# Loading the late expert tiles in separate steps, and a spread and a sum between the pieces of a tile

## The diff under test

Rows get four buffers for three, and are asked for three tiles ahead. The three weights of an expert are asked for separately, each as soon as the product that last read its buffer is done, and each has a semaphore of its own. On TensorE the two pieces of a tile's step are divided, and the spread of C and the sum stand between them. On ScalarE the preparation of the next batches moves behind the tile's copies.

```diff
-        NX, NY = 3, 4
+        NX, NY = 4, 4
...
-            def load_tile(i):
+            def load_weights(i, k, free, landed):
+
                 if i >= 2:
-                    sp.wait_ge(t_out, i - 1)
+                    sp.wait_ge(free, i - 1)
                 e = sp.value_load(ffn.tile_expert[0:1, EARLY + i:EARLY + i + 1], min_val=0, max_val=E - 1)
-                for w, w_dram in zip(tw[i % 2], ffn.weights):
-                    sp.dma_start(w[:, :, :], w_dram[bass.ds(e, 1)].rearrange("a (c p) f -> p (a c) f", p=P)).then_inc(t_weights[i % 2], 16)
+                sp.dma_start(tw[i % 2][k][:, :, :],
+                             ffn.weights[k][bass.ds(e, 1)].rearrange("a (c p) f -> p (a c) f", p=P)).then_inc(landed[i % 2], 16)
+
+            def load_first(i):
+                load_weights(i, 0, t_gate, t_gate_in)
+                load_weights(i, 1, t_up, t_raise_in)
+
+            def load_rows(i):
                 if i >= NX:
                     sp.wait_ge(t_turned, i - NX + 1)
                     sp.wait_ge(t_read, i - NX + 1)
...
+            for i in range(NX - 1):
+                load_rows(i)
+            load_first(0)
             for i in range(LATE):
-                load_tile(i)
+                if i + 1 < LATE:
+                    load_first(i + 1)
+                load_weights(i, 2, t_out, t_lower_in)
+                if i + NX - 1 < LATE:
+                    load_rows(i + NX - 1)
...
-                    between(n, b, par, nxt, more, norm, plain)
                     if g % 2 == 1:
                         if 0 <= (g - 5) // 2 < LATE:
                             hidden_out((g - 5) // 2)
...
+                    between(n, b, par, nxt, more, norm, plain)
...
             def gate(i):
-                pe.wait_ge(t_weights[i % 2], 48 * (i // 2 + 1))
+                pe.wait_ge(t_gate_in[i % 2], 16 * (i // 2 + 1))
...
+            def expert_first(g):
+
+                i = g // 2
+                if g % 2 == 0 and 1 <= i <= LATE:
+                    turn_hidden(i - 1)
+                if g % 2 and i < LATE:
+                    raise_(i)
+
+            def expert_second(g):
+
+                i = g // 2
+                if g % 2 == 0 and i < LATE:
+                    gate(i)
+                if g % 2 and 1 <= i <= LATE:
+                    lower(i - 1)
+                if g % 2 and i + 1 < LATE:
+                    turn_x(i + 1)
...
-                    expert_step(NS * b + n)
+                    expert_first(NS * b + n)
+                    spread_c(b, par, n + 1)
+                    add_up(b, par, n)
+                    expert_second(NS * b + n)
                     between(n, b, par, nxt, more, {}, prepare)
...
-                    spread_c(b, par, n + 1)
-                    add_up(b, par, n)
-                expert_step(NS * b + NS - 1)
+                expert_first(NS * b + NS - 1)
+                expert_second(NS * b + NS - 1)
```

More of the change, by code:

```diff
@@ L1530, in build_mamba @@
         part = cf[:, CF_PART:CF_PART + 1]
-        t_weights = [sem(f"t_weights{i}") for i in range(2)]
+        t_gate_in, t_raise_in, t_lower_in = ([sem(f"t_{name}_in{i}") for i in range(2)] for name in ("gate", "raise", "lower"))
         t_loaded = [sem(f"t_loaded{i}") for i in range(NX)]
@@ L2103, in raise_ @@
                     pe.wait_ge(z_read, HC)
+                pe.wait_ge(t_raise_in[i % 2], 16 * (i // 2 + 1))
                 for c in range(HC):
@@ L2117, in lower @@
                 pe.wait_ge(t_hT, i + 1)
+                pe.wait_ge(t_lower_in[i % 2], 16 * (i // 2 + 1))
                 for c in range(FC):
@@ L2120, in lower @@
                 last.then_inc(t_out, 1)
-            def expert_step(g):
+            def expert_first(g):
                 i = g // 2
[L2125 to L2136, removed]
+                if g % 2 == 0 and 1 <= i <= LATE:
[10 more added lines that the diff above has]
+                    turn_x(i + 1)
             def states(b, par, nxt, more):
```

## The program it belongs to

```python
x = x + attention(layernorm(x))          # x: 8 batches x 512 tokens x 256
x = x + ffn(layernorm(x))                # per expert e: (silu(x w1[e]) * (x w3[e])) w2[e]
x = x + mamba(layernorm(x))              # h = dA_t*h + dBx_t ; y_t = sum over n of h[n]*C_t[n]
x = x + ffn(layernorm(x))
...
E, F, K = 8, 512, 2                      # H = 256
top_vals, top_idx = jax.lax.top_k(x @ router_w, K)
out = jnp.einsum('te,eth->th', combine, expert_out)
```

## Baseline

| | |
|---|---|
| median of 3 runs | 2880.23 us (2874.51 to 2882.29) |
| the profiled execution | 2877.9 us, its span 2876.1 us |
| TensorE busy | 2068.4 us (72%) |
| VectorE busy | 1295.4 us (45%) |
| ScalarE busy | 961.6 us (33%) |
| GpSimd busy | 692.8 us (24%) |
| mean granted clock of TensorE | 0.853 of full |

### Profiler output for the unedited kernel

One profiled execution on the slowest core, in us unless ns is written; L12 is line 12 of the kernel. 1 busy time (PEld: TensorE's weight loads), 2 busy tenths in 40 slices (PEclk: granted clock), 3 DMA queues, 4 the chain that ended last, 5 costly groups with the idle time before them and its releaser, 6 DMA issues. The chain is left out here.

```text
span 2876.1 us, 28372 instructions
## 1 busy us (share of the span) xinstructions
PE 2068.4 (72%) x8482; PEld 1133.9 (39%) x8483; DVE 1295.4 (45%) x2436; ACT 961.6 (33%) x1743; POOL 692.8 (24%) x837
## 2 busy tenths in 40 slices
PE   3788888888849965655655656646667863999998
PEld 1344444444425632322322322323333321566665
DVE  4555554555232224443433443433559994222222
ACT  1244334343412225433413423423425530222222
POOL 0001110111113422311321321321323422344443
PEclk9699999999969987877768778867878985999999
DMA  5521443134045230223223213213210002622221
GB/s 156 93 52 39 90 90 75 42 63 90 24 136 144 46 90 26 77 77 92 77 65 93 77 65 94 76 64 92 72 54 6 17 23 98 175 45 45 45 44 29
DMA packets 140824, 205.39 MB, mean 71 GB/s; under 512 B 16528, under 2 KB 101328, under 8 KB 137552
## 3 DMA queue, kind: packets, MB, share of 16 engines
q1 hardware_dynamic: 108848, 155.79, 19.3%
q0 software_dynamic: 31872, 48.30, 8.3%
HBM read 144.17 MB, written 61.55 MB: 72 GB/s over the span
## 5 line engine op out<-in xcount | busy, mean ns | idle before, releaser
L1945 DVE TENSOR_TENSOR ma_hC<-ma_hs,ma_bC 128x1024 f32<-128x1024 f32 x128 | 156.0, 1219 | 510.8 <-issue 475.9
L2081 PE MATMUL ma_yp<-ma_hC,cf 128*128 128x512 f32 x512 | 306.9, 732 | 0.6 <-DVE ma_hC L1945 0.6
L1935 DVE TENSOR_TENSOR_SCAN ma_hs<-ma_dA,ma_dBx 128x1024 f32<-128x1024 f32 x128 | 300.4, 2347 | 0.0
L458 DVE TENSOR_REDUCE rowmax<-mx 128x1 f32<-128x384 f32 (+3 forms) x352 | 211.9, 638 | 149.6 <-PE mx L605 146.2
L386 ACT ACTIVATE probs<-sc 128x384 f32<-128x384 f32 (+1 forms) x384 | 184.0, 528 | 247.2 <-PE sc L636 245.4
L2089 PE MATMUL ma_tile_g<-cf,ma_txin 128*128 128x128 f32 x80 | 27.0, 440 | 331.0 <-DMA ma_txin<-expert_rows_f 331.0
L1324 DVE TENSOR_TENSOR f_hid<-f_gate,f_up_p 128x512 f32<-128x512 f32 x104 | 71.5, 688 | 400.9 <-PE f_up_p L1374 400.9
L1369 PE MATMUL f_gate_p<-f_w,f_exT 128*128 x416 | 200.2, 604 | 2.1 <-ACT f_exT L1288 1.3
L1392 PE MATMUL f_out_p<-f_w,f_hT 128*128 x832 | 199.2, 383 | 2.7 <-ACT f_hT L1296 1.5
L1374 PE MATMUL f_up_p<-f_w,f_exT 128*128 x416 | 195.8, 593 | 0.0
L603 PE MATMUL mx<-KS,QS 96*128 96x384 bf16 (+3 forms) x512 | 147.8, 335 | 66.3 <-DVE rowmax L458 58.7
(11 more groups left out here) (276 smaller groups left out, 3504.8 us busy)
## 6 DMA issues: line engine op xcount, KB each, us to landing
ma_tw<-in_w_dram SPq DMA_DIRECT2D x120, 512.0 KB, 4.6
f_w<-in_w_dram SPq DMA_DIRECT2D x48, 512.0 KB, 4.8
f_xin<-expert_rows_f POOLq DMA_DIRECT2D x104, 132.5 KB, 2.4
qk_parts<-parts SPq DMA_DIRECT2D x8, 1536.0 KB, 6.1
QS<-qk_parts SPq DMA_DIRECT2D x16, 384.0 KB, 8.6
KS<-qk_parts SPq DMA_DIRECT2D x16, 384.0 KB, 10.0
ma_txin<-expert_rows_f SPq DMA_DIRECT2D x40, 132.5 KB, 5.7
QS<-qk_parts SPq DMA_DIRECT2D x16, 256.0 KB, 10.7
```

What stands on the lines that cost most here:

```text
L458: nc.vector.tensor_reduce(rowmax[:, i, h:h + n], mx[u % 2][:, 0:n * (i + 1) * P].rearrange("p (h k) -> p h k", h=n), AX.X, ALU.max).then_i ...
L1935: nc.vector.tensor_tensor_scan(hs[n % 2][:, :, :].rearrange(flat), dA[n % AHEAD][:, :, :].rearrange(flat), dBx[n % 2][:, :, :].rearrange(f ...
L1945: nc.vector.tensor_tensor(hC[n % 2][:, :, :], hs[n % 2][:, :, :], both(bC), ALU.mult).then_inc(hC_ready, 1)
L2081: last = nc.tensor.matmul(yp[:, c, :], ident, hC[n % 2][:, c, :], start=n == 0, stop=n == NS - 1)
```

## On the chip

The kernel now needs 13.5% less time.

The changed kernel took 2486.02 us (2485.03 to 2489.18) beside 2877.37 us for the kernel before in the same comparison: a ratio of 0.8647, 95% interval 0.8619 to 0.8674, 391 us less. The profiled execution's span is 2484.0 us.

A forecast was written before the change was run, and what follows sets the result against it. TensorE was taken to set the pace, stopping once per tile for rows. 331 us of waits and about 50 from the clock, less 40 of other waits and some VectorE loss, net 340: 2540 us, 2460 to 2630 in 8 of 10.

The forecast's parts named there:

- The waits for rows, 331 us, go nearly whole: TensorE's once-per-tile waits for rows, 331.0 us in 38 between 900 and 2100 us, should go nearly whole.
- No new wait on weights: Weights, asked for about three states (some 22 us) ahead against 8 us to landing, should cause TensorE no new wait.
- The feared way to the other side: Queue held by GpSimd's reading of earlier rows; wait returns on weights, 8.7 us a tile: about 2920 us; slower given 0.03.
- The clock gives about 50 us: TensorE's granted clock rises from 0.79 to some 0.85 to 0.9 with shorter stops, about 50 us over 38 tiles.
- Other waits grow by about 40 us: On TensorE, the turn of the hidden rows waits on ScalarE, 44.4 us so far; such waits may grow by 40.
- VectorE's floor eats part of the clock's gain: VectorE, 97.51 busy in 100 us without tiles, is near its floor, so part of the clock's gain is lost.
- The spread and the sum only change places, at no cost: On TensorE nothing is added; the spread of C and the sum only change places with half of a tile.

## Review

### Why the prediction was right, and where its sizes were off

The main cause is that the late tiles' weights and rows are now asked for well before TensorE needs them. Before, TensorE stopped once per tile, 38 times and 331.0 us in all, for rows that stood in the queue behind weights which were asked for only after the tile two before was finished. After the change no wait for rows or weights is left there. With the new loads alone and the old order of work the kernel took 2458.5 us against 2882.03, which is more than the whole gain.

**The waits for rows, 331 us, go nearly whole: right.** Loading only the rows ahead would not have done it: that kernel took 2711.24 us, and the wait came back as 170.0 us at the gate product, for weights still asked for together behind the lower product. Earlier weights alone were not run, so it is not shown that the rows had to go ahead as well. The Trainium skill (Perfetto Trace Analysis, DMA Optimizations) says that splitting a transfer may let some of it start sooner. No run here makes a transfer smaller; what the runs show is that three transfers asked for one by one, each when its own buffer came free, and not together behind the lower product, made the 170 us go.

**No new wait on weights: right.** The feared way to the other side, the queue held by GpSimd's reading of earlier rows, did not come to bear on TensorE, though it was real: after the change the queue waited 184.3 us, in 12 times, for that reading, and with three tiles of rows ahead TensorE waited for none of it.

**The clock gives about 50 us: right in kind, too small.** In the five batches with late tiles TensorE's busy time fell by 89 us (616.1 to 527.5) for the same products, while the granted clock, 0.76 to 0.78 before, was 0.86 to 0.92. Before, the first sum after a stop of 10.24 us took 3.23 us at a granted clock of 0.58, against 1.88 us at 1.00 for the sum of the next state, a ratio of 1.7 that fits a fall from the 2.4 to the 1.2 GHz level over most of it. The kernel before with its stops filled with idle products, and no load moved, won 47 us (2828.4 against 2875.88) at a granted clock of 0.87 to 0.90 by batch: a stop costs its own length and then slower products behind it. The Trainium skill (TensorE: Matmul & The Clock Gate, HAM oscillation — how this bites in real kernels) describes the same pattern, a wait for a transfer before every tile after which the tile starts cold; the trace agrees, with 3.23 against 1.88 us.

**Other waits grow by about 40 us: right in size, by luck in its source.** The forecast was that the turn of the hidden rows would wait longer for ScalarE once the wait for the rows no longer hid it. That wait was 59.0 us before and 94.8 after, 36 more. But with the new loads alone it was 66.8 us, so the loads uncovered only 8. The other 28 us come with ScalarE's new order: with that order alone put back the wait was 67.1 us. They are five stops, one in each batch, in which ScalarE's copy waits for the row's share that GpSimd works out behind its part of the next batch's preparation. The forecast had put no price on ScalarE's order.

**VectorE's floor eats part of the clock's gain: hardly, as the sum had it.** The forecast took off about 1 us for it (331 and 50 less 40 is 341, and the net was 340). In the five batches VectorE is busy 83 to 92 us of 125.7 to 136.4, TensorE 98 to 109, and TensorE's waits for VectorE's product with B went from 35.6 to 39.7 us, 4 more.

**The spread and the sum only change places, at no cost: wrong.** With the new loads the two new orders cost 27 us, by 2458.5 us without them and 2486.02 with them. Some 13 us come with TensorE's order, which the forecast put at nothing, and some 14 with ScalarE's. With the old loads the same two orders won 29 us (2852.63 against 2882.03). ScalarE's part goes with the five stops above. TensorE's part stays open: with that order the turn of the hidden rows waits no longer (67.1 us against 66.8).

So 2540 us was 54 above the measured 2486. Of these the clock, put too low, makes 39; TensorE's stops, which shrank by 298 us and not by 331 less 40, make 7; and the rest is a gain of some 5 us outside the five batches, the 1 us for VectorE, and a kernel before that was 3 us faster in the comparison than in the profile's own runs. In part the forecast came this near by luck: the new loads alone took 2458.5 us, some 80 below it, and the cost of the two orders, which the forecast did not have, took 27 us of that back.

### What to carry to other kernels

When an engine that works in order waits once per tile for a transfer, look at what the transfer's issue waits for, and release each buffer by its own last reader instead of by the end of the tile; moving one transfer alone moves the wait to the next. Count a removed stop of TensorE as more than its length: here 298 us of idle time took 89 us of slower products with them. And price a reordering by itself, with the other changes in place: this one won with the old loads and lost with the new. A later place for one engine's work also delays what another engine makes of it: ScalarE's preparation, moved behind the tile's copies, made one of those copies wait for GpSimd.

### What was not expected of the hardware

Adding seven products ahead of each wait, work that nobody reads, made the kernel before 47 us faster (2828.4 against 2875.88 us), with a granted clock of 0.87 to 0.90 by batch where it had been 0.76 to 0.78. This was one of two outcomes expected of that run; the prediction of the change had the clock in its sum too, at 50 us for all stops, where 89 came.
